# Two-part keys of a head pair in one stacked tile, with the query's parts copied into both partition halves by DMA

## The diff under test

One fill now makes 256 tokens of the keys of two head pairs instead of one: the product of 128 columns of wk_sb has one head of the pair in each partition half, and KS holds, for each head, the high part in one half and the low part in the other. Four KA and four KB fills stand where eight and eight stood. ScalarE copies and VectorE subtracts in two instructions of 64 partitions for each fill. A score needs each query part in both halves: ScalarE and VectorE write both parts into a staging tile Zs with one instruction each, and four DMAs of SyncE's queue place them in Z. TensorE waits for these DMAs, and ScalarE for them before it writes Zs again. SyncE's program is put in the order of the steps, with the next layer's weights loaded at step 8, ahead of that step's query copies.

```diff
-AHEAD = ((1, 2, 0, 2), (3, 2, 1, 0), (4, 2, 2, 0), (5, 1, 1, 0), (5, 2, 1, 2), (7, 1, 1, 0), (7, 2, 1, 2), (9, 0, 1, 0))
+AHEAD = ((1, 2, 0, 2), (3, 2, 1, 0), (4, 2, 1, 0), (5, 2, 1, 2), (7, 2, 1, 2))
...
-    for p in range(2, NP):
-        put(p - 2, 0, ("KB", g, p))
+    for i in range(1, NQ):
+        put(2 * i - 2, 0, ("KB", g, i))
...
-            put(every - 1, 0, ("KB", g + 1, 0), ("KB", g + 1, 1))
+            put(every - 1, 0, ("KB", g + 1, 0))
...
+        wk_pairs = wk_sb[:, :, :, :].rearrange("p (n h) a d -> p n (h a d)", h=2)
...
-        Kh = sb("Kh", [128, H, S], F32R)
-        Kl = sb("Kl", [128, H, S], F32R)
-        Z = sb("Z", [128, 2, 2, NP, 128], F32R)
+        KS = sb("KS", [128, NP, 2, S], F32R)
+        Z = sb("Z", [128, 2, NP, 2, 2, 128], F32R)
+        Zs = sb("Zs", [128, NQ, 2, 2, 128], F32R)
...
+        def doublings(g, t):
+
+            return 64 * (g * QT + t + 1)
...
+            def double(name):
+
+                _, g, t, i = name
+                wait_read(sp, name)
+                for h in range(2):
+                    for half in range(2):
+                        sp.dma_start(Z[HD * half:HD * half + HD, t % 2, 2 * i:2 * i + 2, h, :, :].bitcast(F32),
+                                     Zs[HD * h:HD * h + HD, i, :, :, :].bitcast(F32)).then_inc(doubled[i], 16)
...
+            def step(g, s, n, own, fills):
+                if s == 8 and g < NG - 1:
+
+                    wait_read(sp, ("KB", g, NQ - 1), ("V", g, QT - 1, 1))
+                    load_keys_values(g + 1)
+
+                    wait_read(sp, ("FN", g), ("FM", g))
+                    load_cross(g + 1)
+                    if g:
+                        wait_read(sp, *[("Q", g - 1, QT - 1, i) for i in range(NQ)])
+                    load_queries(g + 1)
+                    if g:
+
+                        sp.wait_ge(projected, 4 * NP * g)
+                    load_output(g + 1)
+                for slot in fills[s]:
+                    for name in slot:
+                        if name[0] == "Q":
+                            double(name)
...
-                    kl, kh, x = key_views(Kl, name), key_views(Kh, name), product_view(name)
+                    x, low, high = product_view(name), slice(0, HD), slice(HD, 128)
                     dve.wait_ge(split_hi, SPLIT[name] + 1)
-                    dve.tensor_tensor(kl, x, kh.bitcast(F32), ALU.subtract).then_inc(read_done(name), 1)
+                    dve.tensor_tensor(key_view(name, high, 0), x[low, :, :], key_view(name, low, 0).bitcast(F32),
+                                      ALU.subtract)
+                    dve.tensor_tensor(key_view(name, low, 1), x[high, :, :], key_view(name, high, 1).bitcast(F32),
+                                      ALU.subtract).then_inc(read_done(name), 1)
...
-                    dve.tensor_tensor(z[HD:128, 0, :, :], xq[0:HD, :, :], z[0:HD, 0, :, :].bitcast(F32), ALU.subtract)
-                    dve.tensor_tensor(z[0:HD, 1, :, :], xq[HD:128, :, :], z[HD:128, 1, :, :].bitcast(F32),
+                    dve.tensor_tensor(Zs[:, i, :, 1, :], xq, Zs[:, i, :, 0, :].bitcast(F32),
                                       ALU.subtract).then_inc(read_done(name), 1)
...
-                    act.activation(key_views(Kh, name), product_view(name), ACT.Copy).then_inc(split_hi, 1)
+                    x, low, high = product_view(name), slice(0, HD), slice(HD, 128)
+                    act.activation(key_view(name, low, 0), x[low, :, :], ACT.Copy)
+                    act.activation(key_view(name, high, 1), x[high, :, :], ACT.Copy).then_inc(split_hi, 1)
...
-                    act.activation(z[0:HD, 0, :, :], xq[0:HD, :, :], ACT.Copy)
-                    act.activation(z[HD:128, 1, :, :], xq[HD:128, :, :], ACT.Copy).then_inc(split_hi, 1)
+                    if (g, t) > (0, 0):
+
+                        act.wait_ge(doubled[i], doublings(g, t) - 64)
+                    act.activation(Zs[:, i, :, 0, :], xq, ACT.Copy).then_inc(split_hi, 1)
...
-                    for h in range(2):
-                        mm = pe.matmul(Xf[:, READY * h:READY * h + READY],
-                                       wk_sb[:, 2 * name[2] + h, :, :].rearrange("p a d -> p (a d)"),
+                    for m in range(2):
+                        p = 2 * name[2] + m
+                        mm = pe.matmul(Xf[:, READY * m:READY * m + READY], wk_pairs[:, p, HD:3 * HD],
                                        tnT[:, READY * half:READY * half + READY], start=True, stop=True)
...
-                        wait_read(pe, ("Q", g, t, p // 2))
+                        pe.wait_ge(doubled[p // 2], doublings(g, t))
...
-                        z = Z[:, t % 2, h, p, :]
-                        pe.matmul(SC[h][:, :], z, Kl[:, 2 * p + h, :], start=True, stop=False)
-                        pe.matmul(SC[h][:, :], z, Kh[:, 2 * p + h, :], start=False, stop=True).then_inc(scored[h], 1)
+                        keys = KS[:, p, h, :]
+                        pe.matmul(SC[h][:, :], Z[:, t % 2, p, h, 1, :], keys, start=True, stop=False)
+                        pe.matmul(SC[h][:, :], Z[:, t % 2, p, h, 0, :], keys, start=False, stop=True).then_inc(scored[h], 1)
```

More of the change, by code:

```diff
@@ L178, in ahead_fills @@
 def ahead_fills(g):
-    return [("KA", g, p) for p in range(NP)], [("V", g, t, i) for t in range(QT - 1) for i in range(2)]
+    return [("KA", g, i) for i in range(NQ)], [("V", g, t, i) for t in range(QT - 1) for i in range(2)]
 def entry_fills(g):
@@ L185, in entry_fills @@
     return ([("T0", g, t) for t in range(QT)] + keys + values + [("Q", g, 0, i) for i in range(NQ)]
-            + [("KB", g, p) for p in range(2)])
+            + [("KB", g, 0)])
 def count_all():
@@ L357, in build @@
         split_hi = sem("split_hi")
+        doubled = [sem(f"doubled{i}") for i in range(NQ)]
         scored = [sem(f"scored{h}") for h in range(2)]
@@ L389, in read_done, with key_view @@
             return fill_read[BANK[name][0]]
-        def key_views(keys, name):
+        def key_view(name, rows, h):
             tokens = slice(0, READY) if name[0] == "KA" else slice(READY, S)
-            return keys[:, 2 * name[2]:2 * name[2] + 2, tokens]
+            return KS[rows, 2 * name[2]:2 * name[2] + 2, h, tokens]
         def product_view(name):
-            return spare(name)[:, :].rearrange("p (h k) -> p h k", h=2)
+            return spare(name)[:, :].rearrange("p (n k) -> p n k", n=2)
+        def doublings(g, t):
+            return 64 * (g * QT + t + 1)
         def results(g, t):
@@ L427, in _, with load_keys_values @@
             sp.dma_start(cm_sb[:, :], cmask.partition_broadcast(128)).then_inc(ld_mask, 16)
[L428 to L438, removed]
+            def load_keys_values(g):
@@ L439, in _, with load_cross, load_queries @@
                 sp.dma_start(wk_sb[:, :, :, :], wk[g]).then_inc(ld_wk, 16)
                 sp.dma_start(wv_sb[:, :], wv[g]).then_inc(ld_wv, 16)
-                if g:
-                    wait_read(sp, ("FN", g - 1), ("FM", g - 1))
+            def load_cross(g):
                 sp.dma_start(ckv_sb[:, :, :], ckv[g]).then_inc(ld_c, 16)
                 sp.dma_start(cqo_sb[:, :, :, :], cqo[g]).then_inc(ld_c, 16)
-                if g > 1:
-                    wait_read(sp, *[("Q", g - 2, QT - 1, i) for i in range(NQ)])
+            def load_queries(g):
@@ L449, in _, with load_output, load_feed, load_rows @@
                 sp.dma_start(wq_sb[:, g % 2, :, :], wq[g]).then_inc(ld_wq, 16)
-                if g > 1:
-                    sp.wait_ge(projected, 4 * NP * (g - 1))
+            def load_output(g):
                 sp.dma_start(wo_sb[:, g % 2, :, :], wo[g]).then_inc(ld_wo, 16)
-                if g:
-                    wait_read(sp, ("FO", g - 1, QT - 1))
+            def load_feed(g):
                 sp.dma_start(ffw_sb[:, :, :], ffw[g]).then_inc(ld_ff, 16)
                 sp.dma_start(cols_sb[:, :], cols[g]).then_inc(ld_ff, 16)
-                if g:
-                    last = ("T0", g, QT - 1) if goes_on(g - 1) else ("T2", g - 1, QT - 1)
+            def load_rows(g):
+                sp.dma_start(rows_sb[:, :, :], rows[g].partition_broadcast(128)).then_inc(ld_rows, 16)
@@ new lines, in double, with entry @@
+            def double(name):
[5 more added lines that the diff above has]
+                                     Zs[HD * h:HD * h + HD, i, :, :, :].bitcast(F32)).then_inc(doubled[i], 16)
+            def entry(g):
+                if g == 0:
+                    load_keys_values(0)
+                    load_cross(0)
+                    load_queries(0)
+                    load_output(0)
+                    load_feed(0)
+                    load_rows(0)
+                for i in range(NQ):
+                    double(("Q", g, 0, i))
@@ new lines, in step @@
+            def step(g, s, n, own, fills):
[14 more added lines that the diff above has]
+                            double(name)
+                if s == own + AFTER["T0"] + 1 and g < NG - 1:
```

(29 more changed lines are left out.)

## What the kernel has to compute

```python
def _mha(s, t, kv_w, q_w, o_w, o_b, mask):
    kv = s @ kv_w
    k, v = jnp.split(kv, 2, axis=-1)
    q = t @ q_w
    k, v, q = (_heads(k), _heads(v), _heads(q))
    scores = jnp.einsum('bhqd,bhkd->bhqk', q, k) * D ** (-0.5)
    scores = jnp.where(mask[:, None] == 0, jnp.float32(-1000000000.0), scores)
    attn = jax.nn.softmax(scores, axis=-1)
    o = jnp.einsum('bhqk,bhkd->bhqd', attn, v)
    o = o.transpose(0, 2, 1, 3).reshape(t.shape[0], t.shape[1], H * D)
    return o @ o_w + o_b

def step(t, p):
    skv, sq, sow, sob, ckv, cq, cow, cob, w1, b1, w2, b2, pg, pb = p
    tn = _ln(t, norm_g, norm_b)
    t = _mha(tn, tn, skv, sq, sow, sob, tgt_mask) + t
    tn = _ln(t, norm_g, norm_b)
    t = _mha(src, tn, ckv, cq, cow, cob, src_mask) + t
    tn = _ln(t, pg, pb)
    t = t + (jax.nn.relu(tn @ w1 + b1) @ w2 + b2)
    return (t, None)
```

## The kernel as it stood

| what | value |
|---|---|
| time, median of 3 runs | 1982.41 us (1982.02 to 1982.5) |
| span of the profiled execution | 1980.2 us on core 6, 1977.6 to 1980.2 us on all cores |
| PE (TensorE matmul) busy | 1863.0 us, 94% |
| DVE (VectorE) busy | 1392.2 us, 70% |
| ACT (ScalarE) busy | 1299.0 us, 66% |
| DMA | 64.17 MB, mean 32 GB/s; the one queue of SyncE 10.1% of 16 engines |
| granted TensorE clock, every core | 0.980 to 0.981 of full speed |
| high part of a key fill, ACT, 128x512 | 585 ns each |
| low part of a key fill, DVE, 128x512 | 692 ns each |
| query parts, ACT and DVE, two 64x256 each | 372 + 380 ns, 419 + 426 ns |

### One profiled run, no edit

The page is one execution under the profiler, slowest core; times in us unless marked ns, Lnnn a source line. Parts: engine busy times, 40 slices in busy tenths (PEclk is TensorE's granted clock), DMA queues, the critical chain, the costliest instruction groups (busy, mean ns, idle before and its releaser), DMA issues. The chain is left out here.

```text
span 1980.2 us, 46128 instructions; the slowest of 8 cores (1977.6 to 1980.2 us)
## 1 busy us (share of the span) xinstructions
PE 1863.0 (94%) x14957; PEld 1499.1 (76%) x14957; DVE 1392.2 (70%) x3908; ACT 1299.0 (66%) x3292; POOL 335.9 (17%) x846
## 2 busy tenths in 40 slices
PE   6999999999999999999976999999999999999996
PEld 3787788688778778868864887788688778778865
DVE  3687688578668768857854687688578678768854
ACT  2776676667667667766743776677577667667753
POOL 1022112102201211210211022112112202211210
PEclk9999999999999999999986999999999999999997
DMA  4200020020030002000030200120020020012000
GB/s 136 86 1 2 16 87 1 16 87 1 1 99 4 2 16 86 2 16 1 2 93 15 86 2 1 37 65 2 16 87 2 14 88 2 1 34 69 1 16 2
DMA packets 17720, 64.17 MB, mean 32 GB/s; under 512 B 4048, under 2 KB 6992, under 8 KB 13648
## 3 DMA queue, kind: packets, MB, share of 16 engines
q1 hardware_dynamic: 17488, 61.22, 10.1%
HBM read 61.15 MB, written 0.07 MB: 31 GB/s over the span
## 5 line engine op out<-in xcount | busy, mean ns | idle before, releaser
L915 ACT ACTIVATE E<-Ms,nmax 128x512 f32<-128x512 f32 x720 | 514.9, 716 | 359.0 <-DVE nmax L752 358.9
L752 DVE CUSTOM_DVE_ANT_0 Ms<-SC,cap 128x512 f32<-128x512 f32 x720 | 468.9, 688 | 92.2 <-PE SC L1117 87.6
L1150 PE MATMUL PV<-PT,V 128*64 128x128 f32 x5760 | 393.9, 279 | 0.0
L1130 PE MATMUL TR<-ident,E 128*128 128x128 f32 x2880 | 373.4, 273 | 0.8 <-ACT PT L928 0.2
L1130 PEld LDWEIGHTS TR<-ident,E 128*128 128x128 f32 x2880 | 331.4, 141 | 38.2 <-issue 20.0
L1150 PEld LDWEIGHTS PV<-PT,V 128*64 128x64 f32 x5760 | 307.0, 136 | 59.2 <-issue 56.6
L1116 PE MATMUL SC<-Kl,Z 128*128 128x512 f32 x720 | 321.6, 447 | 19.1 <-DVE Kl L692 19.1
L514 POOL COPY rx<-rinv 128x128 f32<-128x128 f32 x360 | 105.9, 294 | 1112.4 <-DVE rinv L763 1103.8
L781 DVE COPY PT<-TR 128x512 f32<-128x512 f32 x360 | 247.9, 688 | 66.0 <-PE TR L1130 61.3
L1117 PE MATMUL SC<-Kh,Z 128*128 128x512 f32 x720 | 283.6, 394 | 0.0
L928 ACT ACTIVATE PT<-TR 128x512 f32<-128x512 f32 x360 | 211.1, 586 | 12.1 <-PE TR L1130 8.2
(11 more groups left out here) (167 smaller groups left out, 2508.0 us busy)
## 6 DMA issues: line engine op xcount, KB each, us to landing
wk_sb<-wk SPq DMA_DIRECT2D x12, 1024.0 KB, 7.3
cqo_sb<-cqo SPq DMA_DIRECT2D x12, 1024.0 KB, 13.6
wv_sb<-wv SPq DMA_DIRECT2D x12, 512.0 KB, 9.2
ckv_sb<-ckv SPq DMA_DIRECT2D x12, 512.0 KB, 11.6
wq_sb<-wq SPq DMA_DIRECT2D x12, 512.0 KB, 13.2
wo_sb<-wo SPq DMA_DIRECT2D x12, 512.0 KB, 13.9
ffw_sb<-ffw SPq DMA_DIRECT2D x12, 512.0 KB, 3.2
rows_sb<-rows SPq DMA_DIRECT2D x12, 192.0 KB, 3.2
```

The costliest lines, as they stand in the source:

```text
L752: dve.tensor_tensor_reduce(Ms[:, n % 2, h, :], SC[h][:, :], cap[:, s // NP, :], -SCALE, 3.0e38, ALU.add, ALU.min, nmax[:, n % 2, h:h + 1]) ...
L915: act.activation(E[:, n % 2, h, :], Ms[:, n % 2, h, :], ACT.Exp, scale=-1.0, bias=nmax[:, n % 2, h:h + 1], accum_out=rsum[:, n % 2, h:h + ...
L1130: mm = pe.transpose(TR[h][:, c * 128:c * 128 + 128], E[:, m % 2, h, c * 128:c * 128 + 128], ident[:, :])
L1150: mm = pe.matmul(PV[HD * h:HD * h + HD, 0:128], V[:, c, pm * 128 + HD * h:pm * 128 + HD * h + HD], PT[:, m % 2, h, c, :], start=(c == 0), ...
```

## On the chip

The edit cost 8.6% of the run time.

The changed kernel takes 2153.72 us (2151.74 to 2154.13) against 1982.43 us, a ratio of 1.0862 (95% interval 1.0849 to 1.0875): 171 us slower, where 85 us were forecast. The profiled execution has a span of 2152.3 us, 172.1 us over the one before.

What follows compares the result with a forecast made beforehand. The prediction took TensorE to bound this part: 1982 us, less about 55 us net gain from fewer key fills, plus about 140 us of stalls for query copies, gave about 2067 us, range 1995 to 2115.

Steps and rivals of the forecast that it cites:

- the copies of the query parts stand in front of two scores in each layer: At steps 8 and 10, scores wait for added DMAs: 11 to 13.5 us a layer, 120 to 150 us in 11 layers.
- The copies for step 10 queue behind the next layer's weights: On SyncE's queue, step 10's copies, issued near 264, land behind the weights at about 275, where the score stood at 262.04.
- The burst: The next layer's weight loads on SyncE's queue: 17.7 us, landing in order, from near 255.4 to near 273.
- a net gain of 45 to 65 us from half as many key fills: On TensorE, 96 fewer fills of 0.86 us: 41 us early plus 20 to 41 us at layer ends, less 15 us.
- half of them in a layer's early steps, to count in full: Half of the 96 removed key fills lie in a layer's early steps and save their full TensorE time, 41 us.
- 1.3 us for that once a layer, at the first score: A layer's first score waits for two copies and two subtractions instead of one each: 15 us over 12 layers.
- Later queries pay nothing: Queries after those of steps 8 and 10 have five or more steps for their copies, so no stall.

## Looking back

### Why the direction of the prediction was right and its size wrong

The forecast was 2067 us, slower by 85 us; the kernel took 2153.7 us, slower by 171 us.

**Main cause: the copies of the query parts stand in front of two scores in each layer.** Right, and right in size. Before the change the parts for step 8 were complete 0.14 us before their score (254.30 and 254.44), so any time of the copies is a wait. The forecast was 11 to 13.5 us of stall a layer and 120 to 150 us in all. The trace after shows 3.67 us at step 8 and 8.80 us at step 10 of the second layer, 12.5 us, and 132.1 us of waits for copies in all, 11.4 us a layer without the two at the entries. Making the four query fills of the second token tile four or five steps earlier, with every copy kept, took the kernel from 2153.7 to 2007.6 us, 1.0017 of before (0.9975 to 1.006); the spans of the profiled executions went from 2152.3 to 1996.3 us, beside 1980.2 us before the change. So 156 of the 172 us went with the waits and with what follows them.

**The copies for step 10 queue behind the next layer's weights.** Right. With the weights loaded at step 20 instead of step 8 the wait at step 10 fell from 8.8 to 3.0 us and the kernel to 2105.2 us. The burst was counted with 17.7 us and took 18.8 us, from 272.62 to 276.69 + 14.7 = 291.4, and the score of step 10 started 1.5 us behind it, where 2.2 us had been counted for the copies. It was forecast 13 us late, 275 for 262.04; against the layer's first score it came 14.1 us later than before (52.9 for 38.8 us, medians). The Trainium skill states that the throttled state is the default and activity releases it ("TensorE: Matmul & The Clock Gate", Part 1); this stretch agrees. Not every such fall costs as much: directly behind the first score of a layer, after 2.9 us of wait, half clock cost at most 0.7 us of steps 0 to 8 (33.4 to 34.1 us, against 33.4 us in layers at full clock), because ScalarE and VectorE set the pace there. Matmuls placed ahead of that score only moved the fall to later steps, where it cost 1.7 us.

**The step that failed: a net gain of 45 to 65 us from half as many key fills.** It was nothing. With the waits for copies out of the way the span was 16 us over that of before, of which up to 19.7 us are waits of key fills for a bank that one of the earlier query fills still holds, and so it was about as before, not 45 to 65 us under it. The 0.86 us that a key fill takes from TensorE was right (255.90 to 256.76), but the prediction had half of them in a layer's early steps, to count in full. Of the eight fills that went from a layer, three had stood in its steps 0 to 8 and five in its end, and they do not count in full. When each fill's products were made twice, in the kernel with the early query fills, a layer's end grew by 3.4 of 4.3 us and steps 0 to 8 by 1.1 of 2.6 us.

What took the gain back is first the way in which a fill is taken up. Before, it was one copy and one subtraction of 128 partitions, 0.59 + 0.69 us. Now it is two and two of 64 partitions, and each takes as long, 0.59 and 0.68 us. At a layer's end the residual chain goes through them: the normalised row (xhat) that TensorE waits for stands behind both subtractions in VectorE's order, and those behind both copies. The prediction counted 1.3 us for that once a layer, at the first score, which was right for that place (the wait went from 1.46 to 2.91 us). It missed the same cost behind two key fills among the feed-forward links, where the waits for xhat went from 0.8 to 2.9 us together. The second part is that fills which had stood in gaps of the feed-forward chain were gone: waits of 2.4 us for its parts appeared where none had been. In all, TensorE's waits in a layer's end grew from 3.2 to 9.3 us, 6.1 us, against 4.3 us of fills saved, and the end of a layer grew from 39.8 to 41.7 us. Steps 0 to 12 went from 46.5 to 47.8 us, with 2.6 us of fills saved and the bank wait of 1.5 us in them.

With the query fills early and one copy and one subtraction for each key fill, and so with scores that are not the reference's, the kernel took 1949.8 us, 0.9717 of before (0.9546 to 0.9889), the end of a layer 37.9 us and steps 0 to 12 took 45.3 us. Its cores at full clock have spans of 1921.6 and 1923.6 us, about 70 us less than with two and two, so the second pair of instructions costs more than the whole gain that was forecast. That this is about 56 us under the kernel before, within the forecast 45 to 65 us, is in part luck: 1.8 us a layer of it, about 20 us, come from steps 12 to 31, where nothing had been forecast (78.9 to 77.1 us in the changed kernel too) and where TensorE waits less for xhat, 30 times in the whole kernel instead of 51. Why these short waits went is open.

**Later queries pay nothing.** Right: of 24 waits for copies 22 are those of steps 8 and 10, and the other two are at the entries of the two blocks, where 6.4 us of wait stayed when the query fills were made earlier.

In sum, of 171 us about 132 are waits for copies and about 23 the slow clock behind the second of them. The rest, some 16 us, was not taken apart: in it are the slow clock between the two waits (granted clock 0.74 to 0.85 in steps 8 to 10), twenty-two waits of TensorE for OT (20.2 us, partly in the same stretches) and the 1.9 us by which each layer's end grew, less the 1.8 us of its steps 12 to 31. The forecast left out the slow clock and took off a gain of about 55 us that did not come.

### What to carry to other kernels

Before work is moved to a DMA, read how long before its use the old producer was done: 0.14 us meant that all of the copy's 3.7 us, and the queue in front of it, became a wait, while five steps of lead made it free. An operand that is cut into halves by partition costs two full instructions on ScalarE and on VectorE; if a chain stands behind them in an engine's order, that eats what TensorE saved. Time taken from TensorE is a gain only less what its consumers add to the same link, and less the gaps that the work had filled, so the end of a layer has to be priced link by link and not by the fills that are gone. And matmuls placed in one wait to keep the clock up have to be checked against the granted clock behind the next wait.

### What the runs showed of the hardware

- A copy of 64 x 512 takes ScalarE 0.59 us and one of 128 x 512 0.60 us; a subtraction takes VectorE 0.68 and 0.69 us. Half the partitions save nothing.
- Four copies of 128 KB from SBUF to SBUF, each landing 2.4 us after its issue, put the score 4.6 us behind the end of the staged part (270.03 to 274.66); the queue's own issuing, 2.52 us for four, is over half of it.
- Another 94 MB of such copies did not show in the time of an exponential: 718 ns with them against 716 ns before.
- Half the granted clock behind a wait cost 2.1 us behind the score of step 10 and 1.7 us in the early steps of a layer behind its second wait, but at most 0.7 us directly behind a layer's first score, where ScalarE and VectorE set the pace.
